# Who takes the rounding constant off in the last stage of a six-stage decoder: ScalarE in place of VectorE

## What was changed

ScalarE does both steps of a half, one behind the other: scale and add the constant, wait for its own write, take the constant off and write bfloat16. VectorE's round step is deleted, with its four places in VectorE's list. The lists of the other engines are unchanged.

```diff
@@ ORDERS["DVE"]
-        "l.quant3 k.hscale0 k.hscale1 l.gate0 l.gate1 l.value0 l.value1 k.round0 l.hidden0 l.hidden1 k.round1 "
-        "l.hscale0 l.hscale1 k.y k.stats l.round0 k.aggr l.round1 k.var k.xn l.y l.stats l.aggr l.var l.xn"),
+        "l.quant3 k.hscale0 k.hscale1 l.gate0 l.gate1 l.value0 l.value1 l.hidden0 l.hidden1 l.hscale0 l.hscale1 k.y "
+        "k.stats k.aggr k.var k.xn l.y l.stats l.aggr l.var l.xn"),
@@ ScalarE, round_step
                     nc.scalar.activation(g_pre[s][:, cols], hid[s][:, cols], ACT.Copy, bias=ROUND,
                                          scale=q2[:, s, 3:4]).then_inc(sem["h_round"], 1)
+                    act.wait_ge(sem["h_round"], ph.at("h_round", s, q))
+                    nc.scalar.activation(hq[:, s, cols], g_pre[s][:, cols], ACT.Copy,
+                                         bias=-ROUND).then_inc(sem["hq_ready"], 1)
@@ VectorE
-                def round_step(s, q, ph=ph):
-                    cols = slice(q * 512, (q + 1) * 512)
-                    dve.wait_ge(sem["h_round"], ph.at("h_round", s, q))
-                    V.tensor_scalar(hq[:, s, cols], g_pre[s][:, cols], ROUND, None,
-                                    ALU.subtract).then_inc(sem["hq_ready"], 1)
...
-                    "value": value, "hidden": hidden, "hscale": hidden_scale, "round": round_step,
+                    "value": value, "hidden": hidden, "hscale": hidden_scale,
```

## What the kernel has to compute

```python
x = _layernorm(x + self_attention(x));   x = _layernorm(x + cross_attention(x, ctx))
x = _layernorm(x + lora_experts(x));     x = _layernorm(x + latent_attention(x))
x = _layernorm(x + cross_attention(x, ctx))
x = _layernorm(x + ffn(x))               # the last stage

def bit_linear(x, w, b):
    gamma_x = clip(max(abs(x), axis=-1), 1e-05)
    scale_x = 127.0 / gamma_x
    x_dq = clip(round(x * scale_x), -128.0, 127.0) / scale_x
    w_dq = ternary(w)                    # -1, 0, 1 times the mean of abs(w)
    return einsum('bsd,hd->bsh', x_dq, w_dq) + b

def ffn(x):                              # 256 -> 1024 -> 256
    gate = silu(bit_linear(x, gate_w, gate_b))
    val = bit_linear(x, val_w, val_b)
    return bit_linear(gate * val, out_w, out_b)
```

## Where the time went without the edit

| | |
|---|---|
| time, median of 3 runs | 219.11 us (217.99 to 219.46) |
| profiled execution, its own time | 218.86 us |
| its span on the slowest core (core 6) | 217.1 us |
| spans of the 8 cores | 213.2 to 217.1 us |
| granted TensorE clock, median of each die | 0.996 and 0.996 |
| PE busy | 192.8 us (89%) |
| DVE busy | 151.1 us (70%) |
| ACT busy | 125.1 us (58%) |
| POOL busy | 63.7 us (29%) |

### Its profile

How to read it: one execution, slowest core, us unless ns; L and a number is a source line. 1 busy time by engine, 2 the same in 40 slices (tenths; PEclk the granted TensorE clock), 3 DMA queues, 4 the chain that set the end, 5 groups by cost and what they waited for, 6 DMA issues and landing times.

```text
span 217.1 us, 4281 instructions; the slowest of 8 cores (213.2 to 217.1 us)
## 1 busy us (share of the span) xinstructions
PE 192.8 (89%) x1458; PEld 140.1 (65%) x1466; DVE 151.1 (70%) x392; ACT 125.1 (58%) x305; POOL 63.7 (29%) x91
## 2 busy tenths in 40 slices
PE   8689988999999999799979699999999889888881
PEld 8454555467655579588779489888756535457660
DVE  0186576684566836873777968885688798979984
ACT  2047766677787836436439464535384768870560
POOL 6031153360802003411338222452643600201011
PEclk9999999999999999999999889999999999999998
DMA  4759999960150049400000000000003300000001
GB/s 58 217 157 266 328 323 284 276 174 3 18 175 5 2 145 299 140 3 0 0 0 3 0 0 2 3 0 0 5 0 95 122 3 0 5 2 0 3 0 48
DMA packets 9365, 17.17 MB, mean 79 GB/s; under 512 B 4256, under 2 KB 6560, under 8 KB 8320
## 3 DMA queue, kind: packets, MB, share of 16 engines
q1 hardware_dynamic: 9344, 16.90, 26.7%
HBM read 16.63 MB, written 0.26 MB: 78 GB/s over the span
## 4 chain that ended last, share of the span: by engine, by line
PE 62%; DVE 16%; issue 8%; ACT 5%; DMA 3%; SPq 2%; POOL 2%; POOLq 0%; ACTq 0%; DVEq 0%
PE bank L600 9%; PE bank L590 9%; PE bank L673 6%; PE bank L628 4%; PE bank L555 4%; DVE kdiag L1098 4%; PE bank L766 3%; PE bank L733 3%; DMA w_self<-in_self_bqkv 3%; PE bank L618 2%; PE bank L691 2%; PE bank L744 2%; PE bank L735 2%; PE bank L686 2%; PE bank L651 2%
## 5 line engine op out<-in xcount | busy, mean ns | idle before, releaser
L1104 DVE TENSOR_REDUCE row_max<-bank 128x4 f32<-128x512 f32 x48 | 31.8, 686 | 11.5 <-PE bank L590 11.4
L888 ACT ACTIVATE probs<-bank,row_max 128x128 f32<-128x128 f32 x112 | 33.2, 375 | 5.4 <-DVE row_max L1104 5.3
L895 ACT COPY probsT<-bank 128x512 f32<-128x512 f32 x48 | 28.2, 588 | 10.1 <-PE bank L600 9.6
L600 PE MATMUL bank<-ident,probs 128*128 128x128 f32 x192 | 31.4, 284 | 1.8 <-ACT probsT L895 1.1
L600 PEld LDWEIGHTS bank<-ident,probs 128*128 128x128 f32 x192 | 21.6, 143 | 12.2 <-ACT probsT L895 6.3
L1444 POOL TENSOR_TENSOR rs<-var,minus_half 128x1 f32<-128x1 f32 x12 | 7.1, 589 | 68.0 <-DVE var L1188 68.0
L590 PE MATMUL bank<-kdiag,qkT 64*128 64x512 f32 x80 | 22.6, 639 | 0.6 <-POOL kdiag L1429 0.2
L479 PE MATMUL bank<-ones 128*128 128x128 f32 x124 | 17.4, 292 | 1.0 <-POOL ones L1375 1.0
L1429 POOL TENSOR_TENSOR kdiag<-qkT,cross_mask 128x512 f32<-128x512 f32 x16 | 16.4, 1040 | 6.1 <-ACT qkT L846 6.1
L479 PEld LDWEIGHTS bank<-ones 128*128 128x128 f32 x124 | 16.4, 207 | 1.8 <-POOL ones L1375 1.0
L1113 DVE TENSOR_TENSOR probs<-bank,row_max 128x512 f32<-128x512 f32 x20 | 13.7, 687 | 1.8 <-PE bank L600 0.8
(11 more groups left out here) (207 smaller groups left out, 397.4 us busy)
## 6 DMA issues: line engine op xcount, KB each, us to landing
raw<-in_lat_o SPq DMA_DIRECT2D x1, 2048.0 KB, 18.8
w_lora_w<-in_lora_w SPq DMA_DIRECT2D x1, 1280.0 KB, 20.7
raw<-in_lat_kv SPq DMA_DIRECT2D x1, 1024.0 KB, 10.5
w_lora_w<-in_lat_q SPq DMA_DIRECT2D x1, 1024.0 KB, 13.0
w_lora_w<-in_lora_w SPq DMA_DIRECT2D x1, 1024.0 KB, 6.0
raw<-in_bit_gate SPq DMA_DIRECT2D x1, 1024.0 KB, 5.8
raw<-in_bit_val SPq DMA_DIRECT2D x1, 1024.0 KB, 9.3
raw<-in_bit_out SPq DMA_DIRECT2D x1, 1024.0 KB, 11.9
```

The source lines that it names most:

```text
L600: mm = pe.transpose(pT_bank[:, j * T:(j + 1) * T], probs[:, g % 2, j, :], ident[:, :])
L888: nc.scalar.activation(probs[:, g % 2, j, :], s_bank(ph, s, g)[:, j * T:(j + 1) * T], ACT.Exp, bias=row_max[:, slot(ph, s, g), j:j + 1]).t ...
L895: nc.scalar.copy(probsT[:, g % 2, :, :].rearrange("p h t -> p (h t)"), pT_bank[:, :]).then_inc(sem["pT_sb"], 1)
L1104: V.tensor_reduce(row_max[:, slot(ph, s, g), :], s_bank(ph, s, g)[:, :].rearrange("p (h t) -> p h t", h=HG), AX_X, ALU.max, negate=True).t ...
```

## On the chip

New time over old: 1.0095, so slower.

| | before | changed |
|---|---|---|
| time, median of 16 runs each | 218.31 us | 220.39 us |
| lowest of them | 217.99 us | 219.51 us |
| ratio of the changed kernel to the one before | | 1.0095, 95% interval 1.0072 to 1.0118 |
| profiled execution, its own time | 218.86 us | 219.51 us |
| its span on the slowest core | 217.1 us | 217.6 us |

The change costs 2.08 us by the medians, a loss clear of noise. The profiled execution of the changed kernel was also the fastest of its 16, so it may show the mild end of the loss. A few executions of 241 to 243 us, in which the cores of a die show a lower granted clock throughout, are left out of every ratio, so a ratio and a quotient of medians differ by a little.

The account below looks back on a forecast made before the run. The last stage was taken as bound by one chain per 128-token tile (scale and round, transpose, copy, y, normalise), with nothing to fill in behind the second tile. +0.1 + 0.9 = +1.0 us on 219.1 gave 220.1 us, range 219.1 to 221.3.

Parts of the forecast that it names:

- the starting figure: Whole kernel before the change: 219.1 us, to which the forecast added its +1.0 us.
- First tile: 0 to 0.1 us: Last stage: later gates and products, but no subtraction before the maximum, so the second tile's scale is 0 to 0.1 us late.
- the first tile's earlier output would buy nothing: Last stage: the first tile's output comes earlier, but VectorE takes it up only behind the second tile's scale.
- Second tile: 0.9 us: Last stage: four ScalarE activations, 2.64 us from 208.9, end at about 211.55 instead of 210.64, 0.9 us later.
- VectorE gives nothing back: Last stage: VectorE, relieved of subtractions, returns none of the loss, as it was waiting there for TensorE.
- The sum, +1.0 us: Whole kernel: +0.1 and +0.9 us on 219.1 us, giving 220.1 us; within 1% had chance 0.86.
- the strongest way to the other side: Second tile's last transposes and products: TensorE idles, runs at half speed, another 1 to 1.5 us, 221.5 us; chance 0.12.

Follow-up runs that it names:

- the second measurement: The changed kernel itself, nothing altered, measured once more against the kernel before: 220.65 us against 218.08, ratio 1.0121, from 4 runs.

## Afterwards

### Why the prediction gave the right direction and half the size

The prediction was a loss of 1.0 us, to 220.1 us, with 219.1 to 221.3 us as the range. The kernel took 220.39 us, inside it; but the kernel before, measured again beside it, took 218.31 us and not 219.11, so the loss was 2.08 us, twice what was forecast. That the absolute time came within 0.3 us was luck: the starting figure, from three runs, was 0.8 us too high.

**The main cause.** Giving ScalarE both rounding steps cost 2.08 us, mainly by two things, of about equal size on the cores hit worst, both in the last 15 us. First, four ScalarE activations in a row now stand where two ScalarE activations overlapped with two VectorE subtractions, and 0.93 us of that lies on the path: it is what was left on every core when TensorE's idle time was filled with dummy matmuls (11.95 us before, 12.88 us then, from the first rounding step to the last normalisation). The second tile alone makes 0.83 us of it. Second, TensorE, which waits for those activations, stood idle 1.34 and 0.88 us and was granted half its clock around the last output product. That added 0.4 to 1.06 us in one profiled execution (7 of 8 cores) and 0.4 to 1.16 us in another (6 of 8). Filling the idle time took it away: the clock was full there on all 8 cores, and the loss went from 2.08 to 1.02 us (ratio 1.0095 to 1.0055).

**First tile: 0 to 0.1 us.** Right. With ScalarE taking off the first tile's constant alone the path grew by 0.07 us. The gates came late, and the VectorE products then waited 0.55 us for them, but VectorE no longer did a subtraction of 0.42 us ahead of the maximum. Those products began 0.29 us late and not 0.4. That the first tile's earlier output would buy nothing also held. What was not seen is what it does to TensorE: it finished that product 0.95 us sooner, counted from the first scaling, and so stood idle 1.34 us instead of 0.25 us ahead of the second tile's transposes.

**Second tile: 0.9 us.** Right. The four activations were summed as 2 x 0.71 + 2 x 0.61 = 2.64 us; they took 210.11 + 0.63 - 208.09 = 2.65 us. With the second tile alone on ScalarE the path grew by 0.83 us. The Trainium skill (ScalarE: Activation LUTs, section "What ACT_TABLE_LOAD costs") gives 186 ns + 0.833 ns per element for immediates and some 93 ns more for a scale read from a tile. An estimate from that is 612 and 706 ns at 512 elements; the trace has 630 and 714 ns for these steps. It also says that activations back to back overlap by about 93 ns: the trace agrees, as the two scalings of before took 1.33 us together and not 1.43. In the changed kernel, where a subtraction waits for the engine's own write, that overlap is gone: the 0.72 us scaling and its subtraction are 0.75 us apart from start to start.

**VectorE gives nothing back.** Right. It waited 2.08 us for TensorE ahead of the last z, where it had waited 0.28.

**The sum, +1.0 us, left the clock out.** This is the step that failed. The prediction named it as the strongest way to the other side (TensorE idle about a microsecond longer, its last products at half speed, another 1 to 1.5 us, 221.5 us) and gave all losses over 1% a chance of 0.12. TensorE did stand idle 1.09 us longer and did lose its clock, but that was the ordinary case and not the exception: 7 of 8 cores in one profiled execution, 6 of 8 in another. It was also smaller than put, 0.4 to 1.2 us on the cores that it hit, as mostly only the last eight matmuls still lay ahead (1.12 us at full clock, 1.91 at half). The time is that of the slowest of 8 cores, and the slowest core was mostly one that had lost clock twice: in 9 of the 16 executions its mean clock was 0.975 to 0.977, as on the cores whose trace shows a fall in the middle and another at the end (0.976 to 0.979), and no core of the kernel before was below 0.987. The page before already held the hint: 12 matmuls on a tile of ones stood in just these gaps, and with them taken out of the kernel before, nothing else touched, 2 of 8 cores lost their clock, y took 1.83 us there, and the kernel ran at a ratio of 1.0038. Its page also shows the clock falling in the middle (two 8s in its row of the granted clock), on the slowest core behind idle times of 1.62 and 0.34 us:

```profile
122.18 0.44 PE L463 MATMUL bank<-ident,xs 128*128 128x128 f32 x2 [1.62 <-DVE xs L1192]
...
123.08 1.89 PE L533 MATMUL bank<-w_lat_down,xT 128*128 128x256 f32 x4 [0.34 <-ACT xT L828]
```

```profile
122.00:123.00 1.00, 0.56 (x4) 1.00 0.00 0
123.00:124.00 1.00, 0.93 (x3) 0.65 0.00 0
124.00:125.00 1.00, 1.00 (x5) 0.50 0.00 0
```

So the kernel before lost clock to pauses of this length already. The Trainium skill (TensorE: Matmul & The Clock Gate, section "What's actually happening") says that TensorE's clock is half or full by how busy it has been of late; the windows agree, at 1.00 and 0.50 with values between only in windows in which it changes.

**What stays open.** The terms shown make 0.93 + 1.16 = 2.09 us at most on one core. The first measurement is at that, 2.08 us; the second, of 4 runs, gave 2.57 us, and the two ratios' intervals overlap. Over all executions an average core's span grew by 2.24 us (2.32 in the second measurement), of which the stretch from the first rounding step to the last normalisation gives 1.57 us (1.60) by the profiled executions. The missing 0.7 us isn't chance in what the slowest core meets, since it stands in the average core, and it is gone when TensorE's idle time is filled: then an average core took 0.84 us more than before. Where it arises is not shown. Falls in the middle of the kernel, worth about 2 us on a core, hit 2 of 8 cores of the kernel before and 4 and 1 of 8 in the changed kernel's two profiles, too few to say whether they became more frequent. Which of the two late idle times matters more was not tried by itself: 1.18 us and then 0.18 us (first tile alone on ScalarE), and 0.32 us and then 0.88 us (second tile alone), both left the clock at full on all 8 cores.

### What to carry to other kernels

Where two engines alternate on the halves of a tile, the hand-over is also an overlap: giving both steps to the slower engine loses it, here 0.83 us for two halves of 512 elements on the last tile, and relief for the other engine is worth nothing where it waits for the result anyway. When a change delays what feeds TensorE near the end of a kernel, add to the sum what its last products cost at half clock, and look whether dummy matmuls already fill those gaps: they were sized for the old gap and have to be sized again. On 8 cores count what the slowest core will see, not what a median one does.

### What the runs showed of the hardware that was not expected

- Pauses of little over a microsecond were enough for the clock to fall, and not on every core. At the last output product it fell behind 1.34 and 0.88 us of idle TensorE time 0.4 us apart (13 of 16 core records) and behind 1.37 and 0.29 us 0.9 us apart (2 of 8), and not behind 1.18 and 0.18 or 0.32 and 0.88 us (0 of 16). In the middle of the kernel before it fell on 2 of the 5 cores that had pauses of 1.62 and 0.34 us.
- At full clock the stretch from the first rounding step to the last normalisation repeats to 0.03 us across cores within each kernel. Of the spread of the cores' spans (213.2 to 217.1 us before), none arises there.
